# An attention layer of 2048 short sequences: a plain v, attend in four array tiles, and attend placed between the two halves of the scores

**Trace summary.** One profiled execution on the slowest core, in us unless ns is written; L12 is line 12 of the kernel. 1 busy time (PEld: TensorE's weight loads), 2 busy tenths in 40 slices (PEclk: granted clock), 3 DMA queues, 4 the chain that ended last, 5 costly groups with the idle time before them and its releaser, 6 DMA issues.

```text
span 156.7 us, 8536 instructions; the slowest of 8 cores (153.7 to 156.7 us)
## 1 busy us (share of the span) xinstructions
PE 139.4 (89%) x3531; PEld 115.9 (74%) x3531; DVE 112.5 (72%) x368; ACT 132.1 (84%) x363; POOL 117.1 (75%) x119
## 2 busy tenths in 40 slices
PE   7489739999999999999999999999999999997850
PEld 2187629888888888888888888888788888885740
DVE  4776616777777777777877777777777778776762
ACT  3438842899999999999999999999989999998681
POOL 7774642688888888888887888888877888856760
PEclk9968996999999999999999999999999999999999
DMA  1899940001110111110111111111111111111123
GB/s 63 221 286 332 350 198 9 6 6 42 48 46 25 66 45 48 41 48 30 36 34 42 46 46 46 48 46 44 46 46 46 40 39 35 33 42 46 48 90 121
DMA packets 4471, 11.48 MB, mean 73 GB/s; under 512 B 912, under 2 KB 1168, under 8 KB 4176
## 3 DMA queue, kind: packets, MB, share of 16 engines
q1 hardware_dynamic: 4432, 10.93, 21.2%
HBM read 5.69 MB, written 5.24 MB: 70 GB/s over the span
## 4 chain that ended last, share of the span: by engine, by line
PE 79%; issue 6%; DVE 4%; POOL 3%; DMA 2%; ACT 2%; POOLq 1%; SPq 0%; DVEq 0%
PE vr_bank L456 21%; PE o_bank L544 20%; PE s_buf L500 19%; PE o_bank L456 11%; PE s_buf L523 8%; DMA w_raw<-w_in 2%; POOL m_diag L214 2%; POOL y_sum L223 1%; DVE y_att L424 1%; POOLq L58 1%; ACT v_bd L273 1%; DVE w_high L368 1%; DVE s_buf L398 1%; DVE y_sum L432 1%; DVE w_first L372 0%
## 5 line engine op out<-in xcount | busy, mean ns | idle before, releaser
L214 POOL TENSOR_TENSOR m_diag<-m_split,ident 128x640 bf16<-128x640 bf16 x32 | 43.9, 1373 | 28.6 <-DVE m_split L413 28.6
L273 ACT COPY v_bd<-vr_bank 64x256 f32<-64x256 f32 x128 | 47.7, 372 | 3.6 <-PE vr_bank L456 1.2
L398 DVE TRANSPOSE_TENSOR_REDUCE s_buf<-s_buf 128x20 f32<-128x640 f32 x32 | 27.7, 865 | 20.6 <-PE s_buf L500 20.6
L223 POOL TENSOR_TENSOR y_sum<-res,y_att 128x512 f32<-128x512 f32 x31 | 39.6, 1279 | 2.6 <-DVE y_att L424 0.5
L500 PE MATMUL s_buf<-qT,kT 32*40 32x40 f32 x2048 | 33.4, 206 | 6.3 <-issue 2.5
L544 PE MATMUL o_bank<-v_bd,pT 128*40 128x66 f32 x1024 | 37.5, 226 | 1.6 <-ACT pT L297 0.8
L500 PEld LDWEIGHTS s_buf<-qT,kT 32*40 32x40 f32 x2048 | 25.7, 116 | 16.6 <-issue 8.5
L456 PE MATMUL vr_bank<-w_first,x_high 128*128 128x256 f32 x128 | 35.3, 307 | 0.9 <-ACT res L278 0.9
L544 PEld LDWEIGHTS o_bank<-v_bd,pT 128*40 128x40 f32 x1024 | 32.1, 119 | 4.0 <-issue 1.5
L456 PE MATMUL vr_bank<-w_second,x_low 128*128 128x256 f32 x128 | 32.6, 287 | 0.0
L424 DVE TENSOR_TENSOR y_att<-o_bank,r_sum 128x256 f32<-128x256 f32 x64 | 27.2, 425 | 4.3
(11 more groups left out here) (43 smaller groups left out, 120.0 us busy)
## 6 DMA issues: line engine op xcount, KB each, us to landing
y<-y_rows SPq DMA_DIRECT2D x64, 80.0 KB
x_raw<-xT_in SPq DMA_DIRECT2D x1, 2560.0 KB, 20.3
x_raw<-xT_in SPq DMA_DIRECT2D x1, 1280.0 KB, 12.3
x_raw<-xT_in SPq DMA_DIRECT2D x1, 640.0 KB, 7.8
x_raw<-xT_in SPq DMA_DIRECT2D x2, 160.0 KB, 4.5
x_raw<-xT_in SPq DMA_DIRECT2D x1, 320.0 KB, 6.7
w_raw<-w_in SPq DMA_DIRECT2D x1, 256.0 KB, 3.9
bias_raw<-bias_in SPq DMA_DIRECT2D x1, 160.0 KB, 3.0
```

Of the source, the lines that this page charges most:

```text
L214: pool.tensor_tensor(m_diag[:], m_split[:, n % 2].unsqueeze(2).to_broadcast([P, BLOCKS, QUAD]), ident[:].unsqueeze(1).to_broadcast([P, BLO ...
L223: pool.tensor_tensor(y_sum[:, n % 3], res[:, n % RB], y_att[:, n % 2], ALU.add).then_inc(sum_ready, 1)
L273: nc.scalar.copy(v_bd[HALF * m:HALF * (m + 1), n % VB, side::SIDES, :, m, 0:DIM], vr_bank[HALF * side:HALF * (side + 1), m::MEMBERS, 0:OUT ...
L398: nc.vector.tensor_reduce(m_part[n % 2].rearrange("k (t b) -> k t b", t=2), s_buf[n % 2][:, :, 0:TOK].rearrange("k t (b c) -> k t b c", c= ...
```

**Old kernel.**

| what | value |
|---|---|
| time, median of 3 runs (lowest to highest) | 159.17 us (156.25 to 159.25) |
| profiled execution, its own time | 158.51 us |
| its span (the 8 cores: 153.7 to 156.7) | 156.7 us |
| granted clock, by core | 0.959 to 0.987; 1.00 between 40 and 120 us |
| between 40 and 120 us, busy of 80 us | PE 78.00, PE weight load 66.42, VectorE 61.89, ScalarE 76.07, GpSimd 66.70 |
| chain that ended last | PE 79% of the span |
| ScalarE copies `v_bd<-vr_bank` | 128, 47.7 us busy, mean 372 ns |
| PE attend, `o_bank<-v_bd,pT` | 1024 matmuls, 37.5 us busy |
| PE scores, `s_buf<-qT,kT` | 2048 matmuls, 33.4 us busy |

**Computes.**

```python
B, F, E = x.shape            # 2048, 40, 64
H, D = (HEADS, ATT)          # 4, 32
q = (jnp.einsum('bfe,oe->bfo', x, Wq) + bq).reshape(B, F, H, D)
k = (jnp.einsum('bfe,oe->bfo', x, Wk) + bk).reshape(B, F, H, D)
v = (jnp.einsum('bfe,oe->bfo', x, Wv) + bv).reshape(B, F, H, D)
att = jnp.einsum('bfhd,bghd->bhfg', q, k) * scale
att = jax.nn.softmax(att, axis=-1)
out = jnp.einsum('bhfg,bghd->bfhd', att, v).reshape(B, F, H * D)
res = jnp.einsum('bfe,oe->bfo', x, Wr) + br
return jax.nn.relu(out + res)
```

**Modification.** v is stored plainly: keys of a side (half of the 128 rows) by pair, head and column, in one ScalarE copy a step; the zeros are gone and the column of ones is set once. Attend's 32 matmuls a step over 128 rows and 66 columns become 64 over 40 rows and 33 columns, in four tiles of the array; in the second bank the two sides stand crossed. It signals once (`o_made`), not once a bank. The normalisation takes one reciprocal and three multiplications (one for the first bank, two of half the rows, which uncross, for the second), so `att_ready` counts three a step. Attend of step n-3, which stood behind the scores of step n-1, now stands between their two head pairs, and waits there for both `q_ready` and `k_ready` of step n. VectorE's order is as before.

```diff
@@ -18,13 +18,13 @@
 GROUP = 8
-PAIRS, SIDES, MEMBERS, STACKS = 4, 2, 2, 4
+PAIRS, SIDES = 4, 2
 TOK = GROUP * FIELDS
 PAIR = HALF + FIELDS
 PAD = PAIRS * PAIR
 REST = P - PAIR
 SCORES = HEADS * FIELDS
-BLOCKS = GROUP * SCORES // (MEMBERS * QUAD)
+BLOCKS = GROUP * SCORES // (SIDES * QUAD)
 VW = DIM + 1
 SCALE = float(EMB) ** -0.5
 LEAST = -3.0e38
...
@@ -83,7 +83,7 @@
         x_low = sb("x_low", [P, XB, PAD + REST], F32R)
         kT = sb("kT", [P, 2, TOK])
         qT = sb("qT", [P, 2, TOK])
-        v_bd = sb("v_bd", [P, VB, STACKS, HEADS, MEMBERS, VW])
+        v = sb("v", [P, VB, PAIRS, HEADS, VW])
         res = sb("res", [P, RB, PAIRS * OUT])
         pT = sb("pT", [P, 2, 2, TOK])
         m_diag = sb("m_diag", [P, BLOCKS, QUAD], BF16)
...
@@ -147,10 +146,9 @@
         LAG_SCORES, LAG_SHIFT, LAG_ATTEND, LAG_ADD, LAG_STORE = 1, 2, 3, 4, 5
         GROUPS = STEPS + LAG_STORE
-        V_PARTS = SIDES * MEMBERS
-
         LAST = STEPS - 1
         W_FIRST_READY, W_READY = 2, 2
+        ATT_PARTS = 3
         X_CLEARED = 4
         def exists(n):
...
@@ -238,11 +236,8 @@
             pool.tensor_tensor(w_second[BIAS_LOW:BIAS_LOW + 1], bias_raw[BIAS_LOW:BIAS_LOW + 1, 0:W_ALL],
                                bias_high[BIAS_LOW:BIAS_LOW + 1], ALU.subtract).then_inc(bias_low_made, 1)
             pool.wait_ge(bias_low_made, 1)
-            for buf in range(VB):
-
-                pool.memset(v_bd[:, buf].rearrange("k a h m v -> k (a h m v)"), 0.0).then_inc(v_cleared, 1)
-                if buf == 0:
-                    low_part(1)
+            low_part(1)
+            pool.memset(v[:].rearrange("k b i h v -> k (b i h) v")[:, :, DIM:VW], 1.0).then_inc(ones_set, 1)
             pool.wait_ge(picks_ready, 2)
             for n in range(GROUPS):
                 if exists(n - LAG_SHIFT):
...
@@ -266,12 +261,9 @@
                 act.wait_ge(vr_made, n + 1)
                 if n >= VB:
-                    act.wait_ge(o_made, 2 * (n - VB + 1))
-                for side in range(SIDES):
-                    for m in range(MEMBERS):
-
-                        nc.scalar.copy(v_bd[HALF * m:HALF * (m + 1), n % VB, side::SIDES, :, m, 0:DIM],
-                                       vr_bank[HALF * side:HALF * (side + 1), m::MEMBERS, 0:OUT].rearrange("k j (h d) -> k j h d", d=DIM)).then_inc(v_ready, 1)
+                    act.wait_ge(o_made, n - VB + 1)
+                nc.scalar.copy(v[:, n % VB, :, :, 0:DIM],
+                               vr_bank[:, :, 0:OUT].rearrange("k i (h d) -> k i h d", d=DIM)).then_inc(v_ready, 1)
                 if n >= RB:
                     act.wait_ge(sum_ready, n - RB + 1)
...
@@ -291,7 +283,7 @@
             def exponentials(n):
                 if n >= 2:
-                    act.wait_ge(o_made, 2 * (n - 1))
+                    act.wait_ge(o_made, n - 1)
                 for j in range(2):
                     act.wait_ge(shifted, 2 * n + j + 1)
                     nc.scalar.activation(pT[:, n % 2, j], s_buf[n % 2][:, j, 0:TOK], ACT.Exp, scale=SCALE).then_inc(p_ready, 1)
...
@@ -320,15 +312,6 @@
                     values_and_residual(n - LAG_SCORES)
                 if exists(n):
                     queries(n)
-                if n < VB:
-                    if n == 0:
-                        act.wait_ge(const_loaded, 16)
-                    act.wait_ge(v_cleared, n + 1)
-                    for m in range(MEMBERS):
-
-                        rows = slice(HALF * m, HALF * (m + 1))
-                        nc.scalar.copy(v_bd[rows, n, :, :, m, DIM],
-                                       consts[rows, C_REAL:C_REAL + 1].unsqueeze(2).to_broadcast([HALF, STACKS, HEADS])).then_inc(sums_set, 1)
                 if n - LAG_SCORES == LAST:
                     swap_maxima(LAST)
                     exponentials(n - LAG_SHIFT)
...
@@ -382,9 +365,9 @@
                 dve.wait_ge(const_loaded, 16)
                 nc.vector.memset(pick[:, FIELDS:HALF], 0.0).then_inc(picks_ready, 1)
                 nc.vector.tensor_copy(ident[:], consts[:, C_PICK:C_PICK + QUAD]).then_inc(picks_ready, 1)
-                for member in range(MEMBERS):
-                    nc.vector.tensor_copy(pick[:, HALF * member:HALF * member + FIELDS],
-                                          consts[:, C_MEMBER + member:C_MEMBER + member + 1].to_broadcast([P, FIELDS])).then_inc(picks_ready, 1)
+                for side in range(SIDES):
+                    nc.vector.tensor_copy(pick[:, HALF * side:HALF * side + FIELDS],
+                                          consts[:, C_SIDE + side:C_SIDE + side + 1].to_broadcast([P, FIELDS])).then_inc(picks_ready, 1)
             def keys(n):
                 dve.wait_ge(k_made, n + 1)
...
@@ -413,22 +396,24 @@
                     nc.vector.tensor_tensor(m_split[to, n % 2], m_all[n % 2][of], m_split[of, n % 2], ALU.subtract).then_inc(m_ready, 1)
             def normalise(n):
-                for j in range(2):
-                    dve.wait_ge(o_made, 2 * n + j + 1)
-                    nc.vector.reciprocal(r_sum[:, j], o_part[:, j, :, DIM]).then_inc(sums_ready, 1)
-                    if n >= 2 and j == 0:
-
-                        dve.wait_ge(sum_ready, n - 1)
-
-                    dve.wait_ge(sums_ready, 2 * n + j + 1)
-                    nc.vector.tensor_tensor(y_att[:, n % 2, half(j)].rearrange("r (a d) -> r a d", d=DIM),
-                                            o_part[:, j, :, 0:DIM], r_sum[:, j].unsqueeze(2).to_broadcast([P, 8, DIM]),
+                dve.wait_ge(o_made, n + 1)
+                nc.vector.reciprocal(r_sum[:], o_part[:, :, :, DIM]).then_inc(sums_ready, 1)
+                if n >= 2:
+
+                    dve.wait_ge(sum_ready, n - 1)
+                dve.wait_ge(sums_ready, n + 1)
+
+                for of, to, j in ((slice(0, P), slice(0, P), 0), (slice(0, HALF), slice(HALF, P), 1), (slice(HALF, P), slice(0, HALF), 1)):
+                    rows = of.stop - of.start
+                    nc.vector.tensor_tensor(y_att[to, n % 2, half(j)].rearrange("r (a d) -> r a d", d=DIM),
+                                            o_part[of, j, :, 0:DIM], r_sum[of, j].unsqueeze(2).to_broadcast([rows, 8, DIM]),
                                             ALU.mult).then_inc(att_ready, 1)
-                    if n == LAST:
-
-                        dve.wait_ge(att_ready, 2 * n + j + 1)
-                        dve.wait_ge(r_ready, n + 1)
-                        dve.wait_ge(y_ready, n - 2)
+                if n == LAST:
+                    dve.wait_ge(r_ready, n + 1)
+                    dve.wait_ge(y_ready, n - 2)
+                    for j in range(2):
+
+                        dve.wait_ge(att_ready, ATT_PARTS * n + (1, ATT_PARTS)[j])
                         nc.vector.tensor_tensor(y_sum[:, n % 3, half(j)], res[:, n % RB, half(j)], y_att[:, n % 2, half(j)],
                                                 ALU.add).then_inc(last_sum_ready, 1)
...
@@ -468,7 +453,7 @@
                 for bank, first, made in ((0, W_Q, q_made), (1, W_K, k_made)):
                     if n > LAG_ATTEND:
-                        pe.wait_ge(att_ready, 2 * (n - LAG_ATTEND - 1) + bank + 1)
+                        pe.wait_ge(att_ready, ATT_PARTS * (n - LAG_ATTEND - 1) + (1, ATT_PARTS)[bank])
                     columns = slice(first, first + OUT)
                     project(o_bank[:, bank, 0:TOK], w_first[:, columns], tokens(x_high[:, n % XB]), 0)
                     if bank == 0:
...
@@ -478,7 +463,7 @@
                             pe.wait_ge(bias_low_made, 1)
                     project(o_bank[:, bank, 0:TOK], w_second[:, columns], tokens(x_low[:, n % XB]), 1).then_inc(made, 1)
-            def scores(n):
+            def scores(n, between=None):
                 if n < 2:
                     pe.wait_ge(scores_cleared, n + 1)
...
@@ -487,28 +472,29 @@
                     pe.wait_ge(p_ready, 2 * (n - 1))
                 pe.wait_ge(q_ready, n + 1)
                 pe.wait_ge(k_ready, n + 1)
-                for pair in range(HEADS // 2):
-                    if pair == 1:
+                for heads in range(HEADS // 2):
+                    if heads == 1:
+                        if between is not None:
+                            attend(between)
                         pe.wait_ge(first_heads_made, n + 1)
-                    for stack in range(STACKS):
-                        for m in range(MEMBERS):
-                            b = SIDES * (MEMBERS * (stack // SIDES) + m) + stack % SIDES
+                    for i in range(PAIRS):
+                        for side in range(SIDES):
+                            tokens_of = slice(FIELDS * (SIDES * i + side), FIELDS * (SIDES * i + side + 1))
                             for t in range(2):
-                                rows = slice(DIM * (2 * pair + t), DIM * (2 * pair + t + 1))
-                                at = FIELDS * (STACKS * pair + stack)
```

(70 more changed lines are left out.)

**Predicted.** TensorE bounded the kernel before; afterwards turn-taking of TensorE and VectorE was to set the loop. Some 158 us, plus 25 for 28 loops, less about 1 for the setup, made 182 us, 80% range 174 to 189.

**After the run.** The changed kernel takes 216.5 us (median of 4 runs, 216.1 to 218.05) against 158.54 us: ratio 1.38, 95% interval 1.363 to 1.397. The ratio compares the fast runs of both kernels alone, and so it is a little above 216.5 / 158.54 = 1.366. The direction was as forecast, the size was not: 58 us more instead of 24, and outside the range.

The account below looks back on a forecast made before the run.

Parts of the forecast that it names:

- Attend moves into VectorE's cycle: In the loop, attend waits for k's copy and delays the next maxima, so TensorE and VectorE take turns: 0.9 us more.
- ScalarE's three saved copies give nothing: On ScalarE, three of the four v copies go away, which was to give not much because attend enters VectorE's loop.
- The loop's length of 5.1 us: Loop with attend between the head pairs: 2.98 + 0.12 + 0.49 + 0.9 + 0.51 + 0.1 = 5.1 us, against 4.17.
- The other terms: In the loop's sum: k's copy 0.49 us, attend 0.9, the second head pair 0.51, signals about 0.1.
- The 1 us that the setup was to give back: Setup before the loops: with no zeros to write into v, it may give back about 1 us.
- Every loop at that length: All 28 loops with attend in the new place were to cost 0.9 us more each, 25 us in all.
- Full clock: TensorE in the loops: full clock was taken for granted in the sum, with no term of its own.
- The rival, VectorE catches up and TensorE stays the bound at 151 us: In the loop, k's copy's wait is hidden and a loop becomes some 3.9 us; about 151 us, chance of faster 0.04.

**Why the prediction was right in its direction and wrong in its size.**

The main cause of the 58 us is that VectorE and TensorE take turns once attend stands between the two head pairs of the scores. In the 28 loops with attend there, a clean loop (full clock, TensorE without gaps) takes 5.49 us, against 4.16 before: 28 x 1.33 = 37 us. It needs both halves of the change. Attend moved alone, in the old form, gave a loop of 4.83 us, and the new form alone, with attend left behind the scores, 4.30; that is 0.67 and 0.14 more, and together 1.33. What the two add to each other beyond their sum, 0.52 us, is the size of the normalisation's growth (0.5 us), which costs time because the normalisation lies in the cycle.

The second cause, which the prediction lacks, is that TensorE then doesn't even keep that pace: the 28 loops sum to 174.7 us a core and not to 28 x 5.49 = 153.7. Gaps inside the small matmuls and stretches at half clock make the other 21. Within 1 us the two are the whole difference of these loops, 174.7 - 117.5 = 57 us. The second cause comes with the new form wherever attend stands, and so in whole kernels the form alone cost more than the place alone: 189.3 against 175.1 us, from 158.54.

- **Attend moves into VectorE's cycle: right.** With nothing but attend moved, in the old form with its block-diagonal v, the kernel took 175.1 us and a loop 4.83 instead of 4.16. With attend moved back behind the scores in the new form it took 189.3 instead of 216.5.
- **ScalarE's three saved copies give nothing: right, as far as seen.** ScalarE's busy time fell from 132.1 to 98.9 us, and the kernel got slower; in the chain that ended last before the change these copies had 1% of the span. No run kept the four copies beside the rest of the new form, so their worth wasn't measured by itself.
- **The loop's length of 5.1 us: too short by 0.4 us.** The term that was mis-sized is the normalisation, put at 0.12 us more for one multiplication more and one reciprocal less. By their durations before (0.42 us, and 0.17 to 0.20) that alone is 0.22 to 0.25. From the start of the quadrant maxima to the start of the maxima over keys it was 72.35 - 70.39 = 1.96 us before and 106.32 - 103.86 = 2.46 us after: 0.5 us more. The third multiplication, over half of the rows, takes as long as one over all of them (0.42 us for 64x256 and for 128x256), and the three follow each other with 0.03 us between, where before the instruction behind a multiplication began 0.07 to 0.08 us ahead of its end. The other terms were fair: attend 0.82 us (0.9 was estimated), the second head pair 0.49 to 0.51, k's copy 0.50. 28 x 0.4 is 11 us. The 1 us that the setup was to give back didn't show: the first maxima of the quadrants started at 13.5 us before and at 13.6 after.
- **Every loop at that length: wrong, 21 us.** The sum took for granted that TensorE would be supplied and at full clock. The change turned 32 matmuls of attend into 64, so a loop has 142 instead of 110 matmuls, each with its weight load. The 64 of attend and the 64 of the scores run off in 0.82 + 2 x 0.5 = 1.8 us at full clock.
- **What stopped TensorE: gaps at fixed places of its instructions.** At certain counts of matmuls (590, 715, 840, 1718, 1843, 1968, 2721, 2846 and so on, 125 apart within a run) TensorE stood still for up to 1.9 us, and the profile shows nothing that it waited for. The counts are the same when attend stands behind the scores. With attend's 64 matmuls made into 32 of twice the columns (for the timing alone, as the output is then not attention), the gaps were nearly gone (15.4 to 0.0 us a core with attend between, 14.4 to 2.3 behind the scores) and the kernel took 199.0 instead of 216.5 us, and 167.1 instead of 189.3. That the gaps hang on the number and the place of TensorE's instructions is thus shown. In all of TensorE's records (matmuls, weight loads, semaphore waits) each of the 93 gaps of over 0.4 us, on all 8 cores, stands at the same place of a block of 256 records, and the trace has one 16 KB transfer of instructions for each such block (36 for 9303 records; 28 for 7255 before the change). That the gaps are waits for such a transfer is inferred from this: each of the 93 ended 2.2 to 3.3 us after the start of one, and 256 instructions of attend and the scores run off in 1.8 us. Of those 16 KB blocks the Trainium skill's page "Runtime: NRT & Kernel Launch", section "Instruction fetch mechanics", says that an engine's code comes in blocks of 256 instructions and that crossing into one is "mostly hidden". The spacing and the size of the transfers agree. That it is hidden holds for the kernel before (0.1 us a core in these loops) and not for the changed one, where the measurement decides.
- **Full clock: wrong; how much it cost is open.** The granted clock of the changed kernel's cores was 0.73 to 0.77, at any moment either 1.00 or 0.50, which is 2.4 or 1.2 GHz; the two levels agree with the Trainium skill's page "TensorE: Matmul & The Clock Gate", "Part 1: The HAM clock gate". In one stretch it fell towards the end of a loop in which TensorE had been busy for 4.73 of 6.08 us, stayed at half for the next, in which TensorE was busy for 6.18 of 6.22 us, and came back in the loop after that. A loop wholly at half clock takes 6.22 us against 5.49. With four matmuls of zeros added to each loop, the time at half clock fell from 84.9 to 27.2 us a core, and the sum of the loops by 5.2 us; but the gaps fell too, by 5.6 us, so the gain can't be put down to the clock.
- **The rival, VectorE catches up and TensorE stays the bound at 151 us: not seen.** With VectorE's normalisation put ahead of the quadrant maxima the kernel took 208.6 us: the cycle then closed over ScalarE's softmax work and q's copy, in 5.73 us a loop.

What stays open: how the 21 us divide between gaps and half clock, since a stretch at half clock also hides a gap, and since the one run that took most of the half clock away moved the gaps as well; whether the 16 KB transfer is what TensorE waits for, for which no run changed the transfers alone; and why the gaps vanished (0.3 us a core) when VectorE normalised first, with as many instructions on TensorE.

**What to carry to other kernels.**

When work is moved in one engine's order, write down the new cycle of waits (who waits for it, and what stands behind it on the other engine) and add its terms up; a new cycle can cost more than any engine's busy time shows. Count instructions beside columns when matmuls are cut smaller: here half the instructions for the same columns was worth 17 us in one place and 22 in the other. Relief on an engine that doesn't end the chain was worth nothing here.

**What the runs showed of the hardware that was not expected.**

- TensorE can stand still for up to 1.9 us in the middle of like matmuls, at fixed counts 125 matmuls (256 of its records) apart, when its instructions are small and dense (64 matmuls with their weight loads in 0.82 us). The kernel before, with 32 fewer matmuls a loop, had 0.1 us of it a core in the same loops.
- Four matmuls of zeros added to each of 28 loops, 0.85 us of work a loop, didn't make the kernel slower (216.5 to 213.7 us): the granted clock rose from about 0.76 to 0.89, and the gaps fell from 15.4 to 9.8 us a core.
- 64 matmuls of 33 columns took 0.82 us in four tiles, 32 of 66 columns 0.68 us; the four tiles, with 40 rows each, ran at 13 ns a matmul, or 21 for twice the columns.
- On VectorE a multiplication over 64 partitions took the same 0.42 us as one over 128.
